# A two-layer block on one core: late cumulation, score banks for the turned output, a moved expert, query squares on GpSimd

**Profile.** One profiled execution on the slowest core, in us unless ns is written; L12 is line 12 of the kernel. 1 busy time (PEld: TensorE's weight loads), 2 busy tenths in 40 slices (PEclk: granted clock), 3 DMA queues, 4 the chain that ended last, 5 costly groups with the idle time before them and its releaser, 6 DMA issues. The chain is left out here.

```text
span 3317.5 us, 58977 instructions
## 1 busy us (share of the span) xinstructions
PE 2691.0 (81%) x21376; PEld 1805.7 (54%) x21376; DVE 2387.5 (72%) x6050; ACT 1641.9 (49%) x3008; POOL 1329.6 (40%) x1664
## 2 busy tenths in 40 slices
PE   0688888888888888888888888888888888888875
PEld 0455655655555555555565555555555555556553
DVE  5467777777777777777777776777777777776774
ACT  0245445555544555544555554555554455554453
POOL 2333344443444444334444334444433344433440
PEclk9799999999999999999999999999999999999987
DMA  3100111110111111011111001111101111101110
GB/s 109 43 25 19 45 45 45 45 45 15 31 45 45 45 45 34 13 44 45 45 45 45 23 23 45 45 45 45 31 15 45 45 45 45 41 11 39 45 43 4
DMA packets 125112, 128.37 MB, mean 39 GB/s; under 512 B 30485, under 2 KB 111769, under 8 KB 124569
## 3 DMA queue, kind: packets, MB, share of 16 engines
q1 hardware_dynamic: 100248, 74.22, 8.1%
q0 software_dynamic: 24576, 50.38, 5.7%
HBM read 18.85 MB, written 4.98 MB: 7 GB/s over the span
## 5 line engine op out<-in xcount | busy, mean ns | idle before, releaser
L782 ACT ACTIVATE probs<-scores 128x768 f32<-128x768 f32 x256 | 207.7, 811 | 331.6 <-PE scores L1504 329.2
L619 POOL TENSOR_TENSOR arena<-arena,root_qk 128x1024 f32<-128x1024 f32 x128 | 252.5, 2003 | 244.1 <-DVE root_qk L1000 244.1
L1428 PE MATMUL work<-w_k,xh 128*128 128x512 f16 x1024 | 304.5, 379 | 0.0
L1607 PE MATMUL pv<-probs,vb 128*32 128x256 f32 (+1 forms) x2048 | 256.3, 379 | 46.9 <-ACT probs L785 46.8
L1479 PE MATMUL work<-ident,arena 128*128 128x128 f32 x1280 | 207.8, 297 | 91.7 <-DVE arena L1122 63.7
L742 ACT ACTIVATE tanh_a<-work 128x512 f32<-128x512 f32 x256 | 152.9, 597 | 236.2 <-PE work L1428 230.1
L1502 PE MATMUL scores<-arena 128*128 128x256 f16 (+1 forms) x1024 | 241.9, 249 | 18.7 <-DMA arena<-o_sb 17.8
L630 POOL TENSOR_TENSOR arena<-o_sb 128x512 f32<-128x512 f32 (+1 forms) x96 | 127.2, 1325 | 277.7 <-DVE o_sb L1136 277.7
L1479 PEld LDWEIGHTS work<-ident,arena 128*128 128x128 f32 x1280 | 149.6, 150 | 152.4 <-issue 124.9
L1503 PE MATMUL scores<-q,k 70*128 70x256 f16 (+3 forms) x1024 | 231.5, 250 | 0.0
L1082 DVE SCALAR_TENSOR_TENSOR arena<-tanh_a,work 128x512 f32<-128x512 f32 x256 | 172.3, 683 | 64.2 <-ACT tanh_a L742 63.9
(11 more groups left out here) (331 smaller groups left out, 7724.8 us busy)
## 6 DMA issues: line engine op xcount, KB each, us to landing
arena<-arena SPq DMA_DIRECT2D x512, 64.0 KB, 2.7
arena<-o_sb POOLq DMA_DIRECT2D x512, 64.0 KB, 2.5
k<-arena SPq DMA_DIRECT2D x256, 64.0 KB, 2.7
q<-o_sb POOLq DMA_DIRECT2D x256, 64.0 KB, 2.4
x_load<-in_L_attn_x SPq DMA_DIRECT2D x32, 128.0 KB, 2.1
x_keep<-in_L_attn_x SPq DMA_DIRECT2D x32, 128.0 KB, 2.3
out<-x_keep SPq DMA_DIRECT2D x32, 128.0 KB, 1.8
arena<-in_L_attn_kconv_w SPq DMA_DIRECT2D x1, 2048.0 KB
```

The costliest lines, as they stand in the source:

```text
L619: pool.tensor_tensor(heads, heads, r, ALU.mult).then_inc(done.sem, 1)
L782: act.activation(probs[slot][:], src, ACT.Exp).then_inc(scores_read[slot], 1)
L1428: last = pe.matmul(out_ap, lhs(a, j), rhs(b, j), start=start and n == 0, stop=stop and n == total - 1)
L1607: last = pe.matmul(dst, vb[:, s, head, :], flat[:, s * 2 * T + i * width:s * 2 * T + (i + 1) * width], start=s == 0, stop=s == 1)
```

**Timings so far.**

| | before |
|---|---|
| median of 3 runs | 3326.87 us (3320.56 to 3327.48) |
| the profiled execution | 3319.27 us, span 3317.5 us |
| TensorE busy | 2691.0 us (81%) |
| VectorE busy | 2387.5 us (72%) |
| ScalarE busy | 1641.9 us (49%) |
| GpSimd busy | 1329.6 us (40%) |
| mean granted TensorE clock | 0.938 of full speed |
| one square on GpSimd, 128x512 (L604, 128 of them) | 1088 ns |
| the gate's logarithm on VectorE in one segment (L1037 to L1049, 1638.52 to 1642.24 us) | 3.72 us |
| one scaling of k or q on GpSimd, 128x1024 (L619, 128 of them) | 2003 ns |

**Task.**

```python
def attention(x):                      # 16 heads of 64, forgetting gate
    q, k, v, g = x @ Wq, short_conv(x @ Wk), short_conv(x @ Wv), x @ Wg     # 4 taps, then silu
    q, k = group_rmsnorm(q), group_rmsnorm(k)
    cum = cumsum(log_sigmoid(x @ Wf + bf))
    scores = q k^T / 8 + cum[t] - cum[s], causal
    out = softmax(scores) @ v
    return (rmsnorm(out) * onw * silu(g)) @ Wo

def ffn(x):
    h = rms(x); x = x + attention_of_16_heads_of_8(h) @ wo.T   # first 32 features muted
    xf = rms(x); wts = top-2 of softmax(xf @ gate_w.T)
    o1 = (silu(xf @ e1_w1.T) * (xf @ e1_w2.T)) @ e1_down.T      # the gated expert
    return x + wts[0]*o0 + wts[1]*o1 + wts[2]*o2 + wts[3]*o3    # the other three use gelu

x = x + layernorm(attention(layernorm(x)))
x = x + layernorm(ffn(layernorm(x)))
```

**Modification.** The cumulation of the gate is taken from between the value projections and put after the fourth; its logarithm (`gates_log`) comes later on VectorE, and its split (`split_cum`) moves from the next segment's query and key stretch to the end of the segment. The turned output goes to the two score banks in tiles of 128x1024 rather than to four work and spare banks of 128x512. The output projection with the layernorms behind it moves into the next segment, after q00 and k00. The two projections of the gated expert (e1a, e1b) with their activation move from between the q and k projections to the end of attention A. Single stages of attention change their places. The four squares of the queries are done by GpSimd on the copies in SBUF; ScalarE only copies.

```diff
-           ("B", "route"), ("X", "v00"), ("X", "v01"), ("X", "cum"), ("A", "yT0"), ("A", "yT1")])
-
-SPARE = [("A", "q00"), ("E", "e2a"), ("B", "hT"), ("B", "qkv0"), ("B", "qkv1"), ("A", "q01"), ("E", "e3a"), ("A", "q10"),
-         ("E", "e0"), ("A", "q11"), ("E", "e2b"), ("E", "e1a"), ("E", "e1b"),
-         ("X", "v10"), ("X", "v11"), ("A", "yT2"), ("A", "yT3"), ("A", "attn_out")]
+           ("B", "route"), ("B", "e1a"), ("B", "e1b"), ("X", "v00"), ("X", "v01"), ("X", "cum")])
+
+SPARE = [("A", "q00"), ("B", "attn_out"), ("E", "e2a"), ("B", "hT"), ("A", "q01"), ("B", "qkv0"), ("B", "qkv1"),
+         ("E", "e3a"), ("A", "q10"), ("E", "e0"), ("A", "q11"), ("E", "e2b"), ("X", "v10"), ("X", "v11")]
 ATTENTION = [("B", f"B{p}") for p in range(PAIRS)] + [("A", f"A{p}") for p in range(PAIRS)]
-SCORES = [("E", "e3b"), ("E", "e2c")] + ATTENTION
-TURNED = ["kT0", "qT0", "kT1", "qT1", "kT2", "qT2", "kT3", "qT3", "yT0", "yT1", "yT2", "yT3"]
+SCORES = [("E", "e3b"), ("E", "e2c")] + ATTENTION + [("A", "yTa"), ("A", "yTb")]
+TURNED = ["kT0", "qT0", "kT1", "qT1", "kT2", "qT2", "kT3", "qT3", "yTa", "yTb"]
...
+            def square_q(t, half):
+                def stage(seg):
+                    lo = half * HALF
+                    pool.wait_ge(*used(seg, f"q{t}{half}"))
+                    pool.tensor_tensor(qsq[:, t, lo:lo + HALF], qs[:, t, lo:lo + HALF], qs[:, t, lo:lo + HALF],
+                                       ALU.mult).then_inc(q_squared.sem, 1)
+                return "A", stage
...
-            run(pool, square_k(0, 0), square_k(0, 1), ("B", square_b), ("B", weight_q), ("B", norm_b), square_k(1, 0), square_k(1, 1),
+            run(pool, square_q(0, 0), square_k(0, 0), ("B", rstd_o), ("B", rstd_b), square_k(0, 1), square_k(1, 0),
+                ("B", square_b), ("B", weight_q), square_q(0, 1), ("B", norm_b), square_k(1, 1), square_q(1, 0), square_q(1, 1),
                 ("A", norm_qk), ("X", rstd_a), ("A", lambda s: stack_q(s, 0)),
                 ("A", lambda s: stack_q(s, 1)), ("A", lambda s: stack_q(s, 2)), ("A", lambda s: stack_q(s, 3)),
                 ("E", rstd_f), ("B", square_x2), ("A", lambda s: square_o(s, 0)),
-                ("B", route), ("A", lambda s: square_o(s, 1)), ("A", lambda s: square_o(s, 2)), ("A", norm_o),
-                ("A", rstd_o), ("A", rstd_b))
+                ("A", lambda s: square_o(s, 1)), ("B", route), ("A", lambda s: square_o(s, 2)), ("A", norm_o))
...
-                    act.activation(qsq[:, t, lo:lo + HALF], bank[:], ACT.Square).then_inc(q_squared.sem, 1)
                     act.activation(qs[:, t, lo:lo + HALF], bank[:], ACT.Copy).then_inc(work_freed[slot], 1)
...
+            def turned_y(seg):
+                for n, name in enumerate(("yTa", "yTb")):
+                    slot = score_ring.place(seg, name)[0]
+                    filled(seg, name)
+                    act.activation(yT[0][:, 4 * n:4 * n + 4, :].rearrange("p c t -> p (c t)"),
+                                   score_banks[slot][:].rearrange("p i t -> p (i t)"), ACT.Copy).then_inc(hi_a.sem, 1)
...
             run(act, project_q("q00"), tanh_kg_of("k00"), tanh_kg_of("k01"), gelu_of("e2a", h2a), ("B", copy_hT),
-                copy_qkv(0), copy_qkv(1), tanh_kg_of("k10"), project_q("q01"), gelu_of("e3a", h3a), project_q("q10"),
-                gelu_of("e0", h0), tanh_kg_of("k11"), project_q("q11"), gelu_of("e2b", h2b), ("E", tanh_e1),
-                gelu_of("e3b", h3b), ("B", copy_first_k), ("B", copy_first_q), gelu_of("e2c", h2c), ("B", fetch_exp),
-                attend_b(0, 1), ("B", copy_other_pads), ("E", hi_e1), attend_b(2), turn("kT", k_turned, 0), attend_b(3), turn("qT", q_turned, 0), attend_b(4),
+                tanh_kg_of("k10"), project_q("q01"), copy_qkv(0), copy_qkv(1), gelu_of("e3a", h3a), tanh_kg_of("k11"),
+                project_q("q10"), gelu_of("e0", h0), project_q("q11"), gelu_of("e2b", h2b), gelu_of("e3b", h3b),
+                ("B", copy_first_k), ("B", copy_first_q), gelu_of("e2c", h2c), ("B", fetch_exp),
+                attend_b(0, 1), ("B", copy_other_pads), attend_b(2), turn("kT", k_turned, 0), attend_b(3), turn("qT", q_turned, 0), attend_b(4),
                 turn("kT", k_turned, 1), attend_b(5), ("B", lambda s: copy_outT_b(s, 0)), turn("qT", q_turned, 1),
                 turn("kT", k_turned, 2), attend_b(6), turn("qT", q_turned, 2), turn("kT", k_turned, 3), attend_b(7),
                 turn("qT", q_turned, 3), ("B", lambda s: copy_outT_b(s, 1)),
                 attend_a(0, 1), ("B", copy_aT), attend_a(2, 3), ("B", keep_head), tanh_kg_of("g00"), tanh_kg_of("g01"),
-                attend_a(4), tanh_kg_of("g10"), tanh_kg_of("g11"), ("X", copy_xT), attend_a(5), ("B", copy_xfT),
-                attend_a(6), ("X", gate), attend_a(7), ("B", route), ("B", keep), v_unit(0), v_unit(1),
-                v_unit(2), v_unit(3), turn("yT", yT, 0, 1, 2, 3), ("B", fetch_gelu))
+                attend_a(4), tanh_kg_of("g10"), tanh_kg_of("g11"), attend_a(5), ("X", copy_xT), attend_a(6),
+                ("X", gate), ("B", copy_xfT), attend_a(7), ("B", tanh_e1), ("B", route), ("B", hi_e1), ("B", keep),
+                v_unit(0), v_unit(1), v_unit(2), v_unit(3), ("A", turned_y), ("B", fetch_gelu))
...
             def split_cum(seg):
-                dve.wait_ge(*used(segments[seg.n - 1], "cum"))
+                dve.wait_ge(*used(seg, "cum"))
                 dve.tensor_copy(c_parts[:, 0, :], c_res[:]).then_inc(cum_split.sem, 1)
-                dve.wait_ge(cum_split.sem, seg.at("A", cum_split, 1))
...
+            def split_y(seg):
+                for n, name in enumerate(("yTa", "yTb")):
+                    slot = score_ring.place(seg, name)[0]
+                    dve.wait_ge(hi_a.sem, seg.of(hi_a, TURNED.index(name) + 1))
+                    hi, lo = (part[:, 4 * n:4 * n + 4, :].rearrange("p c t -> p (c t)") for part in yT)
+                    dve.tensor_tensor(lo, score_banks[slot][:].rearrange("p i t -> p (i t)"), hi, ALU.subtract)\
+                       .then_inc(scores_read[slot], 1)
...
-            run(dve, silu_kg("k00"), ("B", layernorm_b), silu_kg("k01"), ("B", split_hT), gelu_lo("e2a", h2a),
-                ("A", lambda s: sum_qk(s, 0, "k")), ("B", root_b), silu_kg("k10"), gelu_lo("e3a", h3a), ("B", pads),
-                gelu_lo("e0", h0), silu_kg("k11"), gelu_lo("e2b", h2b), ("A", lambda s: sum_qk(s, 0, "q")),
-                ("E", swiglu), ("A", lambda s: sum_qk(s, 1, "k")), ("A", lambda s: sum_qk(s, 1, "q")), ("A", root_qk),
-                ("A", split_cum), ("B", first_norm), turn("kT", k_turned, 0), turn("qT", q_turned, 0),
+            run(dve, silu_kg("k00"), ("B", stats_of_o), ("B", layernorm_o), ("B", stats_of_b), silu_kg("k01"),
+                ("B", layernorm_b), gelu_lo("e2a", h2a), ("B", split_hT), silu_kg("k10"),
+                ("A", lambda s: sum_qk(s, 0, "k")), ("B", root_b), gelu_lo("e3a", h3a), silu_kg("k11"), ("B", pads),
+                gelu_lo("e0", h0), gelu_lo("e2b", h2b), ("A", lambda s: sum_qk(s, 0, "q")),
+                ("A", lambda s: sum_qk(s, 1, "k")), ("A", lambda s: sum_qk(s, 1, "q")), ("A", root_qk),
+                ("B", first_norm), turn("kT", k_turned, 0), turn("qT", q_turned, 0),
                 gelu_lo("e3b", h3b), turn("kT", k_turned, 1), turn("qT", q_turned, 1), ("X", stats_x),
-                gelu_lo("e2c", h2c), turn("kT", k_turned, 2), ("E", swiglu_lo), turn("qT", q_turned, 2),
+                gelu_lo("e2c", h2c), turn("kT", k_turned, 2), turn("qT", q_turned, 2),
                 ("X", layernorm_x), turn("kT", k_turned, 3), turn("qT", q_turned, 3), ("E", route_weights),
                 ("B", outputs_b), ("E", lambda s: mix(s, (0, 1, 2, 3))), copy(0),
                 ("E", stats_of_out), copy(1), ("E", finish), ("B", residual_b), silu_kg("g00"), silu_kg("g01"), copy(2),
-                ("B", normalize_b), silu_kg("g10"), silu_kg("g11"), ("X", split_xT), copy(3), ("X", gates),
-                ("B", split_xfT), copy(4), ("B", route), ("A", lambda s: sum_o(s, 0)), copy(5), ("X", gates_log),
-                copy(6), ("A", lambda s: sum_o(s, 1)), copy(7), ("A", lambda s: sum_o(s, 2)), ("A", root_o), silu_v(0),
-                silu_v(1), ("X", take_cum), ("A", gate_o), silu_v(2), silu_v(3), turn("yT", yT, 0, 1, 2, 3),
-                ("A", stats_of_o), ("A", layernorm_o), ("A", stats_of_b))
+                ("B", normalize_b), silu_kg("g10"), silu_kg("g11"), copy(3), copy(4), ("X", split_xT), copy(5),
+                ("X", gates), ("B", split_xfT), ("A", lambda s: sum_o(s, 0)), copy(6), ("B", route), ("B", swiglu),
+                ("A", lambda s: sum_o(s, 1)), copy(7), ("A", lambda s: sum_o(s, 2)), ("A", root_o), silu_v(0),
+                silu_v(1), ("X", gates_log), ("A", gate_o), silu_v(2), silu_v(3), ("B", swiglu_lo), ("X", take_cum),
+                ("A", split_y), ("X", split_cum))
...
-            def turn_y(seg, units):
+            def score_tile(seg, name):
+
```

(105 more changed lines are left out.)

**Outcome.** Slower: a run takes 1.5% more time than it did.

The change makes the kernel slower. After it the median is 3366.8 us (3361.01 to 3370.97, 4 runs) against 3323.72 us for the kernel before in the same session; the ratio is 1.0146 with a 95% interval of 1.0121 to 1.0172. The profiled execution has a span of 3364.7 us, 47.2 us more than before.

What follows compares the result with a forecast made beforehand. TensorE, busy for 81% of the span, was taken to bound the kernel; what could be gained was its pauses. Gains of 210 us, a fifth set against losses, left 170 us less: 3155 us, range 3060 to 3245 us.

Steps and rivals of the forecast that it cites:

- the query squares on GpSimd: GpSimd takes four squares a segment, 1.09 us each, but is busy for only 40%.
- only moves: Gated expert's projections on TensorE: claimed only to change place, with no gain or loss set for them.
- the layernorms that now share a segment with the second attention: Layernorms beside the second attention that needs them: with attention A's earlier start, a fifth of 210 us set against them.
- the slower end: Layernorms and squares delay GpSimd's scaling and q transfers; attention A waits 8 us more a segment, about 3400 us; slower: 0.07.
- The output projection's wait: TensorE's 58.4 us wait for the turned output's last halves: behind q00 and k00 it should find them.
- The wait before turning x: TensorE's 28.6 us wait for a gate's bank before turning x: a step of attention now stands before it.
- A new pause of some 2 us: TensorE before turning the output: logarithm (3.72 us) now precedes the gating; some 2 us expected even with gating under 3.83 us.
- The half-speed matmuls behind the cumulation: Two matmuls behind the cumulation's pause take 1.03 rather than 0.59 us; counted within the 55 us there.
- Low halves of k and q: Turns wait 63.7 us for them, mostly because VectorE first splits the cumulation; the split leaves, 45 us counted as gain.
- The matmuls at and behind the cumulation: The cumulation and the first six matmuls: some 1.8 us a segment, 55 us in all.
- the 210 us: Sum of the gains counted from TensorE's pauses and slow matmuls, before a fifth was set against possible losses.
- a fifth of the gain: Part of the 210 us set against the moved layernorms and attention A's possible wait for stacked queries.

**Why the prediction was wrong.**

Forecast was a gain of about 170 us, to 3155 us; measured was a loss of 1.46%, 3366.8 against 3323.72 us.

**The step that failed.** The prediction charged the query squares on GpSimd with GpSimd's own time: four of them at 1.09 us, on an engine that was busy for only 40%. What they cost is VectorE's time, and then TensorE's. Three GpSimd squares, the last of k and the last two of q, fell beside VectorE's padding of k and q (casts and subtractions into wider tiles, which TensorE then turns for the second attention). A cast that takes 0.28 us took 1.12 us there and a subtraction 1.25 instead of 0.41 us, in 31 of 32 segments. TensorE waited 87.8 us in all for the padded k (2.3 us before), and the twelve expert matmuls behind that pause took 2.74 instead of 1.49 us, at a granted clock of 0.50 instead of 1.00. The kernel before had shown the effect: there the first cast of the padding took 1.12 us beside the last square of k, and the second, with no square beside it, 0.28 us.

A second step failed with it: that the gated expert "only moves". Its two projections had held TensorE for some 2.0 of the 2.6 us by which it came after the padding in one segment of the kernel before; with them gone it met the slow padding. With the query squares alone put on GpSimd in the kernel before, the expert in its old place, both casts of k were slowed (1.12 us each, the subtraction not), but TensorE waited only 3.9 us for the padded k; that kernel took 3350.15 us, about 1% more, through other waits. The expert's part was read from the timelines and not tested alone.

**The main cause, shown.** With one wait added, so that GpSimd starts those three squares after the padding and all work is otherwise the same, the kernel took 3273.15 us: a ratio to the kernel before of 0.986 (0.9828 to 0.9893) instead of 1.0146. The wait for the padded k fell to 9.5 us and TensorE's busy time from 2706.4 to 2664.0 us. The overlap of the squares with the padding thus costs about 2.9%, some 94 us, and turns a gain of 1.4% into a loss. The last square of k is one of the three and lay beside the padding in the kernel before too, so the added wait takes away a little more than the change had brought. With the query squares back on ScalarE the kernel took 3323.03 us and that wait was 13.0 us. So the layernorms that now share a segment with the second attention, which the prediction had named as a danger, do not make the padding late by themselves. Nor was it the slower end that the prediction described, about 3400 us since attention A waits 8 us more in each segment for its stacked queries: that wait rose by 2 us a segment (17.8 to 78.7 us in all), mostly through the order of two stages (below).

**The likely mechanism.** The Trainium skill, page "SBUF — State Buffer", section "Who interferes with whom", says that VectorE and GpSimd share a pair of ports to SBUF: a cast, or a VectorE instruction with two inputs in SBUF, can contend with GpSimd, the one that issues first keeps the pair for its whole instruction, and the other blocks; a reduction never contends. The traces agree: the blocked casts end with a square, the subtraction of two SBUF tiles is blocked too, and the sums over squares took 1.27 us for two with GpSimd at work beside them, as against 1.26 us without it in the kernel after. In the kernel with the added wait the first of two such subtractions began 0.16 us before a square, and it was the square that took 2.02 instead of 1.04 us; it waited out both subtractions, and not only the one that had begun. The ports themselves show in no trace.

**What was right.** The output projection's wait was to vanish behind the next q and k: it fell from 58.4 to 2.5 us. The wait before turning x (28.6 us) did vanish. A new pause of some 2 us was foreseen before the turning of the output: it was 1.4 us a segment, and the gating of the output before it became quicker, as expected (3.83 to 2.36 us). The half-speed matmuls behind the cumulation are gone too: the first two of the next value projection take 0.59 instead of 1.03 us.

**Terms that were mis-sized.** Without the overlap the gain was about 1.4%, some 45 us, and not 170. Low halves of k and q: 26 us came back (63.7 to 37.3 us) and not 45, though a step of VectorE's split of the cumulation did shrink from 2.10 to 0.41 us. The matmuls at and behind the cumulation gave back some 40 us of TensorE's busy time where 55 were counted, and the cumulation itself still waits 28.2 us for its logarithm, which was set at nothing. The first scores of attention A were moved ahead of the turning of values; the waits for stacked queries and for copied values went from 43.0 to 79.5 us together. With this alone put back the kernel took 3343.22 us, 23.6 us less. Turning the normed rows waits 35.4 instead of 5.7 us; the router waits 16.2 us for its input's low half (1.1 us before) and the moved expert 14.4 us for the router's bank. These three were read from the waits and not tested alone. As an estimate from these rows, about 170 of the 210 us came back; the waits that arose elsewhere took 96 us where a fifth of the gain, 42 us, was held in reserve; and the padding with the matmuls behind it took 120 us (85.5 us more of waiting, 34.3 us more of expert matmuls), where nothing was set against the squares' place. That makes a loss of 46 us, where the span grew by 47.2 us; smaller waits that rose or fell are left out, so that the sum comes so near is partly luck.

**What to carry to other kernels.**

Before work moves to GpSimd, look at what VectorE does at that moment, and at who waits for it: the price is paid in VectorE's instruction times, not in GpSimd's share of the span. Where the overlap hurts, move the GpSimd work in time before moving it back; here one added wait was worth some 94 us, twice what the whole change gained with it. And when TensorE's pauses are taken away one by one, count the slack of every input that it will then meet earlier.

**What the runs showed that was not expected.**

A blocked VectorE instruction is booked as busy: the same 5986 instructions took 2285.2 us with the query squares on GpSimd and 2185.4 us without them, and no list of waits names the squares for it. Besides the padding, two single steps are slowed in this way, and stay so with the added wait: one of 128x64 numbers in the norm of the second attention's k and q (0.91 instead of 0.20 us) and one cast of the cumulation's split (1.12 instead of 0.28 us).

Taking the squares off GpSimd altogether (3323.03 us) was worth less than holding three of them back (3273.15 us). TensorE's busy time differs by 32.3 us between the two for the same matmuls; 21.3 us of it are the score matmuls of the first attention, which in one segment stand at a granted clock of 0.86 and 0.71 behind a wait for stacked queries, and at full clock in the other kernel. Why the clock falls there stays open.

The split of the cumulation over 16 partitions took five steps in 8.3 us (1690.98 to 1699.25 us) beside GpSimd's scaling of k and q in the kernel before, and 2.6 us (1587.88 to 1590.51 us) at its new place, where GpSimd squared a single tile beside it.
